# Layer 0 of a two-layer cross-attention kernel: the loop over 16 rows rewritten as a pipeline of 64 slots

## The chip, the cores and the metric

The kernel runs on one core of a Trainium2 chip. The metric is the device time of one execution in microseconds (us). Before the change the median of three runs is 3668.63 us (3665.51 to 3671.3).

The core has five engines that run their own instruction lists and meet only at semaphores: PE (TensorE, matrix products into PSUM), DVE (VectorE), ACT (ScalarE), POOL (GpSimd, which touches SBUF only) and SP (SyncE, which issues most DMAs).

## The reference

Sixteen rows of 512 tokens by 512 features go through two layers. The change concerns layer 0, a cross-attention against 77 context tokens with 16 heads of 32 features:

```python
q = (x @ Wq + bq);  k = (ctx @ Wk + bk);  v = (ctx @ Wv + bv)      # 16 heads of 32
scores = q k^T / sqrt(32)
scores = 0.5 * (scores * mask) + 0.5 * scores                       # = scores * (0.5 + 0.5 mask)
attn = softmax(clip(scores, -50, 50))                               # over 77 keys
resid = x + (attn v) @ Wo + bo
y = (resid - mean) * rsqrt(var + 1e-5) * gamma + beta
```

Layer 1 is a Mamba-2 block, which begins with a root-mean-square norm of y, and a second cross-attention of 8 heads. Everything is float32.

## The kernel before

The program is four stages, one after the other, with a barrier of all engines between two: `keys_values` (keys and values of both layers from the context, into scratch tensors in HBM), `layer0`, `mamba`, and the second attention. Names in the profile lose the digit of the layer, so `l_x` belongs to layer 0 in the second stage and to layer 1 in the fourth.

A product that has to be near float32 is made as three products of fp32r parts (`mm3`, L90 to L93): each operand is split into a high part (a copy to fp32r) and a low part (what the copy lost). Plain float32 matrix products are used where operands are small.

`layer0` works on one row of 512 tokens at a time. Feature tile m (4 of them, 128 features) holds 4 heads.

- X: the transposed row `x_in` (1 MB) is loaded in one DMA. Two of its four tiles are rounded on DVE (L501) and two on ACT (L403); POOL makes the low parts (L599).
- A, first half: PE makes the query of a tile in 12 products; ACT adds the bias and rounds (L412), DVE makes the low part (L511).
- A, second half: per head, PE makes scores in 3 products; the keys lie in a zero-padded tile of 128 partitions, split into high and low as well. DVE multiplies by the mask factor (L519) and clips (L521), and ACT takes the exponential (L418), 77x512 each.
- B: per tile, PE multiplies probabilities by values (L352) and by ones for the sums (L356), four heads side by side in column groups. The reciprocal comes from exp(-ln) on ACT (L425, L428) with one Newton step on DVE (L528, L530), and DVE scales (L534). ACT and POOL split the context (L434, L605). PE projects each 128-token tile in 12 products, DVE adds x and bo (L556; POOL has added bo to x in L608) and takes mean and variance (L558 to L561).
- C and R: inverse roots of the variance and of the mean square as Ln and Exp on ACT, with four small DVE steps each (`refine`, L489 to L495). DVE normalises (L574), POOL applies gamma and beta (L633, L635), ACT squares and sums (L460).

The order of the work on every engine is written out by hand: `turns` steps the stages' generators by the letters of `ORDER`, with `LAGS` rows between the stages. An engine executes its list in that order and waits in it.

```python
LAGS = {"X": 0, "K": 0, "V": 1, "A": 1, "B": 2, "C": 3, "R": 4}
ORDER = "BBCBBBAAAABBBAARAAABBBABAAAXVAAAAABBAAAAAABBAAAACBBBBAVAAAABCAAAAAAAK"
```

Of the kernel before, what the change touches and what calls it, by code (L numbers as in the profile page):

```python
# [5 lines left out]
F32 = mybir.dt.float32  # L6
# [6 lines left out]
P = 128  # L13
# [94 lines left out]
def keys_values(nc, a, scratch):  # L108
    with ExitStack() as ctx:
# [25 lines left out]
        k0_biased, k0_high, k0_low, k1_ready = s.one("k0_biased"), s.one("k0_high"), s.one("k0_low"), s.one("k1_ready")  # L135
        k0h_stored, k0l_stored, k1_stored = s.dma("k0h_stored"), s.dma("k0l_stored"), s.dma("k1_stored")
# [7 lines left out]
        def tensor_program(e):  # L144
            w = Waiter(e)
            for b in range(rows):
# [8 lines left out]
                for l in range(2):  # L155
                    w.wait_ge(x_copied, b)
                    w.wait_ge(wk_loaded[l])
                    w.wait_ge(k1_ready if l else k0_biased, b - 1)
                    for m in range(KT):
                        for k in range(KT):  # L160
                            last = e.matmul(ps[:, 2 + l, m * KV_TILE:(m + 1) * KV_TILE],
                                            wk[l][:, k, m * P:(m + 1) * P], x_f[:, k, :], start=(k == 0), stop=(k == KT - 1))
                    last.then_inc(k_summed[l].sem, 1)

        @block.scalar
        def scalar_program(e):
# [11 lines left out]
            for t in range(rows + 1):  # L178
# [16 lines left out]
        def vector_program(e):  # L195
# [7 lines left out]
            for t in range(rows + 1):  # L203
# [4 lines left out]
                if b >= 0:  # L208
# [18 lines left out]
        def sync_program(e):  # L227
# [15 lines left out]
            for t in range(1, rows + 1):  # L243
# [12 lines left out]
            for stored in (k0h_stored, k0l_stored, k1_stored, *v_stored):  # L256
                w.wait_ge(stored, rows - 1)


def layer0(nc, a, scratch, rows):  # L260
    with ExitStack() as ctx:
# [6 lines left out]
        xs = [sb(f"x{h}", [P, KT, S], F32R) for h in "hl"]  # L268
        qs = [sb(f"q{h}", [P, KT, S], F32R) for h in "hl"]
        kp = [sb(f"k{h}", [P, H0, C], F32R) for h in "hl"]  # L270
        v = sb("v", [C, D])
        m_in, mf = sb("m_in", [C, S]), sb("mf", [C, S])
        sc = sb("sc", [C, 4, S])
        pt = sb("pt", [C, H0, S])
        lg, rd, nr = sb("lg", [P, 2, S]), sb("rd", [P, 2, S]), sb("nr", [P, 2, S])
        cn = sb("cn", [P, 2, S])
        cs = [sb(f"c{h}", [P, KT, S], F32R) for h in "hl"]
        xb = sb("xb", [P, TQ, D])
        res = sb("res", [P, TQ, D])
        y = sb("y", [P, TQ, D])  # L280
        sq = sb("sq", [P, D])
        st, mv = sb("st", [P, TQ, 6]), sb("mv", [P, TQ, 2])
        var, rstd, tmp = sb("var", [P, TQ]), sb("rstd", [P, TQ]), sb("tmp", [P, TQ])
# [3 lines left out]
        raw = {"wq": res, "wo": y}  # L287

# [6 lines left out]
        xT_loaded, keys_loaded, mask_loaded = s.dma("xT_loaded"), s.dma("keys_loaded", 2 * HPT), s.dma("mask_loaded")
        values_loaded, x_loaded = s.dma("values_loaded"), s.dma("x_loaded")
        x_high_even, x_high_odd, x_low = s.one("x_high_even", 2), s.one("x_high_odd", 2), s.one("x_low", KT)
        factor = s.one("factor")
        q_summed, q_high, q_low = (s.one(n, KT) for n in ("q_summed", "q_high", "q_low"))
        scored, masked, clipped, exped = (s.one(n, H0) for n in ("scored", "masked", "clipped", "exped"))  # L300
        weighed, logged, guessed, corrected, inverse, divided = (s.one(n, KT) for n in ("weighed", "logged", "guessed", "corrected", "inverse", "divided"))
        c_high, c_low, x_biased = (s.one(n, KT) for n in ("c_high", "c_low", "x_biased"))
        projected, summed, stats, means = (s.one(n, TQ) for n in ("projected", "summed", "stats", "means"))
        var_ready, rstd_log, rstd_guess, rstd_step = s.one("var_ready"), s.one("rstd_log"), s.one("rstd_guess"), s.one("rstd_step", 4)
        normed, scaled, shifted, squared = (s.one(n, TQ) for n in ("normed", "scaled", "shifted", "squared"))
        rms_ready, rinv_log, rinv_guess, rinv_step = s.one("rms_ready"), s.one("rinv_log"), s.one("rinv_guess"), s.one("rinv_step", 4)
        y_stored, rinv_stored = s.dma("y_stored"), s.dma("rinv_stored")
# [5 lines left out]
        def banks(m):  # L313
            return 4 + 2 * (m % 2)

        @block.tensor
        def tensor_program(e):
            w = Waiter(e)

            def scores(b):  # L320
                for m in range(KT):
                    for k in range(KT):
                        w.wait_ge(x_low, b, k)
                        w.wait_ge(wq_low, 0, k)
                        w.wait_ge(masked, b - 1, 12 + m)
                        last = mm3(e, ps[:, m, :], [w_[:, k, m * P:(m + 1) * P] for w_ in wq], [x_[:, k, :] for x_ in xs], k == 0, k == KT - 1)
                    last.then_inc(q_summed.sem, 1)
                    yield
                    yield
                for h in range(H0):  # L330
                    m = h // HPT
                    w.wait_ge(q_low, b, m)
                    if h < 4:
                        w.wait_ge(q_low, b, h)
                    else:
                        w.wait_ge(masked, b, h - 4)
                    if h == 0:
# [1420 lines left out]
```

## Time and profile before

| | |
|---|---|
| median of 3 runs | 3668.63 us |
| the profiled execution, its own time | 3669.98 us |
| its span, first to last instruction | 3668.2 us |
| stage 1, keys and values | 0 to 159.8 us |
| stage 2, layer 0 | 159.8 to 1014.2 us |
| stage 3, Mamba | 1014.2 to about 3008 us |
| stage 4, second attention | about 3008 to 3668.2 us |
| busy share of the span: PE, DVE, ACT, POOL | 90%, 68%, 37%, 36% |

The shares are averages over four stages with different limits, so the stage of the change is read by itself. Busy time counts instructions on an engine; a busy PE is pipelined and not at its peak for that. Waits are given by the engine that waited and the instruction that released it.

### The profile page before, as it was taken

How to read it: one execution, taken by the hardware profiler on the slowest of the kernel's cores; microseconds unless marked ns; L12 is line 12 of the kernel's file. 1: busy time of each engine (PE TensorE's matmuls, PEld its weight loads, DVE VectorE, ACT ScalarE, POOL GpSimd, SP SyncE). 2: the span in 40 equal slices, each digit the busy share in tenths (PEclk: the TensorE clock that was granted, in tenths of full speed). 3: DMA queues.
4: the chain of work that ended last, by engine and by line, in shares of the span. 5: the costliest groups of instructions: out<-in, count | busy, mean ns of one | idle time of the engine just before them, and what ended most of it. 6: DMA issues, size and time to landing. Idle time of an engine off the chain costs nothing. (4 is left out here: it accounts for less than half of the span.)

```text
span 3668.2 us, 48486 instructions
## 1 busy us (share of the span) xinstructions
PE 3311.9 (90%) x17352; PEld 2340.3 (64%) x17352; DVE 2484.9 (68%) x4631; ACT 1373.7 (37%) x3106; POOL 1307.1 (36%) x1167
## 2 busy tenths in 40 slices
PE   8799988898639999999999999999999967999998
PEld 7655555555327766676667766776667645777776
DVE  2289999999748766776667666875677636666643
ACT  2244444444323222222222222222222216766663
POOL 0045556555514433453335333443344311111110
PEclk9899999999769999999999999999999978999999
DMA  4422222222131222222122212122222234444522
GB/s 134 143 71 65 77 73 77 83 70 72 48 111 62 89 64 65 81 70 79 59 76 67 84 62 76 61 90 61 68 77 74 70 114 142 138 154 134 171 79 94
DMA packets 204848, 319.54 MB, mean 87 GB/s; under 512 B 82992, under 2 KB 83248, under 8 KB 202048
## 3 DMA queue, kind: packets, MB, share of 16 engines
q1 hardware_dynamic: 199056, 315.63, 27.3%
q8 instruction: 138, 2.26, 0.3%
q10 hardware_dynamic: 5552, 0.82, 0.2%
q14 instruction: 102, 0.84, 0.1%
HBM read 235.52 MB, written 80.84 MB: 86 GB/s over the span
## 5 line engine op out<-in xcount | busy, mean ns | idle before, releaser
L91 PE MATMUL mb_ps<-mb_yh,mb_wih 128*128 128x512 f32 x1216 | 516.6, 425 | 8.9 <-ACT mb_g L995 3.8
L93 PE MATMUL mb_ps<-mb_yh,mb_wil 128*128 128x512 f32 x1216 | 483.2, 397 | 0.0
L92 PE MATMUL mb_ps<-mb_yl,mb_wih 128*128 128x512 f32 x1216 | 481.0, 396 | 0.0
L1057 DVE SCALAR_TENSOR_TENSOR mb_cv<-mb_ps,mb_cw,mb_cv 128x511 f32<-128x511 f32 (+2 forms) x480 | 359.1, 748 | 179.3 <-ACT mb_cv L1010 122.9
L943 PE MATMUL mb_ps<-mb_wo,mb_u 128*128 128x512 f32 x1024 | 453.3, 596 | 3.2 <-POOL mb_u L1222 3.2
L1210 POOL TENSOR_TENSOR mb_xw<-mb_xp,mb_lm 128x192 f32<-128x192 f32 x256 | 131.5, 514 | 826.5 <-DVE mb_xp L1139 826.5
L943 PEld LDWEIGHTS mb_ps<-mb_wo,mb_u 128*128 128x128 f32 x1024 | 193.9, 191 | 224.3 <-issue 216.7
L1214 POOL TENSOR_TENSOR mb_gm<-mb_lm,mb_g 128x512 f32<-128x512 f32 x256 | 328.7, 1284 | 0.0
L1134 DVE TENSOR_TENSOR_SCAN mb_lm<-mb_de,mb_ps 128x512 f32<-128x512 f32 x256 | 298.3, 1206 | 3.5 <-POOL mb_xw L1210 3.5
L91 PEld LDWEIGHTS mb_ps<-mb_yh,mb_wih 128*128 128x128 f32 x1216 | 229.9, 189 | 73.3 <-DVE mb_cv L1057 11.1
L93 PEld LDWEIGHTS mb_ps<-mb_yh,mb_wil 128*128 128x128 f32 x1216 | 229.9, 189 | 55.8
L92 PEld LDWEIGHTS mb_ps<-mb_yl,mb_wih 128*128 128x128 f32 x1216 | 231.0, 190 | 51.4 <-issue 7.2
L1654 POOL TENSOR_TENSOR l_sc<-l_sc,l_rs 128x616 f32<-128x616 f32 x64 | 77.9, 1217 | 516.2 <-DVE l_rs L1632 516.2
L91 PE MATMUL l_ps<-l_woh,l_ch 128*128 128x512 f32 x512 | 216.9, 424 | 38.1 <-DVE l_cn L534 33.1
L1222 POOL TENSOR_TENSOR mb_u<-mb_yw,mb_sz 128x512 f32<-128x512 f32 x128 | 166.7, 1302 | 237.2 <-DVE mb_yw L1172 237.2
L91 PE MATMUL l_ps<-l_xh,l_wqh 128*128 128x512 f32 x512 | 217.6, 425 | 21.8 <-POOL l_xl L599 20.3
L418 ACT ACTIVATE l_pt<-l_sc 77x512 f32<-77x512 f32 x256 | 161.7, 632 | 193.5 <-DVE l_sc L521 193.5
L1139 DVE TENSOR_TENSOR mb_xp<-mb_ps,mb_dtT 128x512 f32<-128x512 f32 x128 | 86.1, 672 | 217.8 <-PE mb_ps L898 217.8
L1034 ACT ACTIVATE mb_sq<-mb_u 128x512 f32<-128x512 f32 x112 | 70.8, 632 | 389.2 <-POOL mb_u L1222 389.2
L92 PE MATMUL l_ps<-l_wol,l_ch 128*128 128x512 f32 x512 | 212.5, 415 | 0.0
L93 PE MATMUL l_ps<-l_woh,l_cl 128*128 128x512 f32 x512 | 212.3, 415 | 0.0
L1013 ACT ACTIVATE mb_xs<-mb_cv 128x512 f32<-128x512 f32 x128 | 80.9, 632 | 347.2 <-DVE mb_cv L1057 347.2
(221 smaller groups left out, 7127.7 us busy)
## 6 DMA issues: line engine op xcount, KB each, us to landing
mb_de<-scratch_decay SPq DMA_DIRECT2D x128, 512.0 KB
mb_pb<-scratch_prefix SPq DMA_DIRECT2D x256, 128.0 KB, 3.1
l_x_in<-in_xT SPq DMA_DIRECT2D x16, 1024.0 KB, 7.3
l_xb<-in_x SPq DMA_DIRECT2D x16, 1024.0 KB, 5.4
scratch_y<-l_y SPq DMA_DIRECT2D x16, 1024.0 KB, 3.9
mb_y<-scratch_y SPq DMA_DIRECT2D x64, 256.0 KB, 4.4
scratch_o<-mb_o SPq DMA_DIRECT2D x64, 256.0 KB, 2.0
l_o_in<-scratch_o SPq DMA_DIRECT2D x64, 256.0 KB, 5.3
```

Source lines behind the costliest of these rows:

```text
L91: e.matmul(out, w[0], x[0], start=start, stop=False)
L92: e.matmul(out, w[0], x[1], start=False, stop=False)
L93: return e.matmul(out, w[1], x[0], start=False, stop=stop)
L418: e.activation(pt[:, h, :], sc[:, h % 4, :], ACT.Exp).then_inc(exped.sem, 1)
L943: last = e.matmul(ps[:, 5 + q % 2, :], u[:, k, q * P:(q + 1) * P], wo[:, k, :], start=(k == 0), stop=(k == MI - 1))
L1013: e.activation(xs[:, f, :], cv[:, n, :], ACT.Silu).then_inc(x_ready.sem, 1)
L1057: e.scalar_tensor_tensor(out=cv[:, ring, n:S], in0=ps[:, bank, 0:S - n], scalar=cw[:, j, k:k + 1], in1=cv[:, ring, n:S], op0=ALU.mult, op1 ...
L1134: e.tensor_tensor_scan(lm[:, j, :], de[:, m % 2, j, :], ps[:, EYES, :], 0.0, ALU.mult, ALU.add).then_inc(l_ready.sem, 1)
L1139: e.tensor_tensor(xp[:, m % 2, :, :].rearrange("p c (j d) -> p c j d", j=2), ps[:, 2, :].rearrange("p (c j d) -> p c j d", c=TQ, j=2), dtT ...
L1210: e.tensor_tensor(xw[:, n, :, cols], xp[:, n, 0:TQ - 1, cols], lm[:, j, P - 1:(TQ - 1) * P:P].unsqueeze(2).broadcast_to([P, TQ - 1, 64]), ...
L1214: e.tensor_tensor(gm[:, n, j, :], lm[:, j, :], g[:], ALU.mult).then_inc(gm_ready.sem, 1)
L1222: e.tensor_tensor(u[:, m, :], yw[:], sz[:, m % 3, :], ALU.mult).then_inc(u_ready.sem, 1)
```

## The change

In stage 1 layer 0's keys are no longer split: one addition of the bias on DVE gives `k0s`, and one DMA stores it (before: an addition, a copy on ACT, a subtraction on DVE and two stores).

`layer0` is now one loop over slots t. Each slot carries one (row, tile) item i = 4 * row + tile of every step, and steps of the chain stand a fixed number of slots behind each other: query 0, score and mask 1, weigh 2, divide 3, project 7, root 8, normalise 12, square 13. What was per head is per tile now:

- Scores: the keys of a tile lie unpadded on 128 partitions, and four plain float32 products of 32 partitions each go to four row groups and four PSUM banks. Query and keys are not split, so DVE's L511 and eight products per tile are gone.
- Mask, clip and exponential take a tile's four heads in one instruction of 77x2048, in place.
- Rounding of x and normalising move from DVE to ACT (normalising as an activation with scale and shift), the root steps from DVE to POOL, which also makes the shift.
- `x_in`, y and x are moved in pieces of 256 KB, several rings get longer, and PSUM banks for query, values, sums and output become single.

```diff
+    SLOTS = rows * KT
+    MASK, WEIGH, DIVIDE, PROJECT, ROOT, NORM, SQUARE = 1, 2, 3, 7, 8, 12, 13
+    QR, PR, XR, RR, YR = 2, 2, 4, 6, 4
...
-        LAGS = {"X": 0, "K": 0, "V": 1, "A": 1, "B": 2, "C": 3, "R": 4}
-        ORDER = "BBCBBBAAAABBBAARAAABBBABAAAXVAAAAABBAAAAAABBAAAACBBBBAVAAAABCAAAAAAAK"
...
-                    mm3(e, ps[0:C, h % 4, :], [k_[:, h, :] for k_ in kp], [q_[:, m, :] for q_ in qs]).then_inc(scored.sem, 1)
+                w.wait_ge(q_ready, i)
+                w.wait_ge(masked, i - 1)
+                for j in range(HPT):
+                    part = slice(j * HD0, (j + 1) * HD0)
+                    done = e.matmul(ps[0:C, j, :], kt[part, b % 2, m, :], qt[part, i % QR, :], start=True, stop=True)
...
+            for t in range(END):
+                if 0 <= t - MASK < SLOTS:
+                    score(t - MASK)
+                if t < SLOTS:
+                    query(t)
+                if 0 <= t - PROJECT < SLOTS:
+                    project(t - PROJECT)
+                if 0 <= t - WEIGH < SLOTS:
+                    weigh(t - WEIGH)
...
+            for t in range(END):
+                if 0 <= t - DIVIDE < SLOTS:
+                    guess(t - DIVIDE)
+                if 0 <= t - SQUARE < SLOTS:
+                    square(t - SQUARE)
+                if KT + t < SLOTS:
+                    split_x(KT + t)
...
+                    w.wait_ge(q_summed, t)
+                    w.wait_ge(scored, t - QR)
+                    e.activation(qt[:, t % QR, :], ps[:, QUERY, :], ACT.Identity, bias=bq[:, t % KT:t % KT + 1]).then_inc(q_ready.sem, 1)
+                if 0 <= t - NORM < SLOTS:
+                    normalise(t - NORM)
...
+                    w.wait_ge(divided, t - DIVIDE)
+                    w.wait_ge(projected, last(b - 2))
+                    e.activation(cs[0][:, b % 2, m, :], cn[:], ACT.Copy).then_inc(c_high.sem, 1)
+                if 0 <= t - MASK < SLOTS:
+                    i = t - MASK
+                    w.wait_ge(clipped, i)
+                    e.activation(pt[:, i % PR, :, :], pt[:, i % PR, :, :], ACT.Exp).then_inc(exped.sem, 1)
...
+            def add_rest(i):
+                b, q = divmod(i, TQ)
+                w.wait_ge(projected, i)
+                w.wait_ge(x_biased, i)
...
+                    w.wait_ge(normed, i)
...
+                    e.tensor_tensor(y[:, i % YR, :], y[:, i % YR, :], gamma[:], ALU.mult).then_inc(scaled.sem, 1)
...
+                    e.tensor_tensor(xb[:, i % XR, :], xb[:, i % XR, :], bo[:], ALU.add).then_inc(x_biased.sem, 1)
```

In PE's slot `project` waits until the residual before it has been added (`summed`), and `weigh` for the exponential of its own item and the division of the item before. ACT's `guess` is the Ln and Exp of the sums, `split_x` there the high part of x and on POOL the low part. DVE's and POOL's slots are shown next.

How the lists stand against each other is shown for DVE and POOL. DVE before, at the place where a row's first scores start (`l_ql` low query, `l_nr` and `l_cn` the division, `l_sc` scores, `l_xh` rounded x):

```order
L511 SCALAR_TENSOR_TENSOR l_ql<-l_ps,l_bq,l_qh 128x512
L528 TENSOR_TENSOR l_nr<-l_ps,l_rd 128x512
L530 SCALAR_TENSOR_TENSOR l_nr<-l_nr,l_rd 128x512
L534 SCALAR_TENSOR_TENSOR l_cn<-l_ps,l_nr 128x512
L519 TENSOR_TENSOR l_sc<-l_ps,l_mf 77x512
L521 TENSOR_SCALAR l_sc<-l_sc 77x512
L528 TENSOR_TENSOR l_nr<-l_ps,l_rd 128x512
L530 SCALAR_TENSOR_TENSOR l_nr<-l_nr,l_rd 128x512
L534 SCALAR_TENSOR_TENSOR l_cn<-l_ps,l_nr 128x512
L519 TENSOR_TENSOR l_sc<-l_ps,l_mf 77x512
L521 TENSOR_SCALAR l_sc<-l_sc 77x512
L501 CAST l_xh<-l_x_in 128x512 x2
```

DVE after, one whole slot in the middle of the stage (`l_pt` the scores of four heads, `l_res` the residual, `l_mv` its statistics):

```order
L498 TENSOR_TENSOR l_pt<-l_ps,l_mf 77x2048
L477 TENSOR_TENSOR l_nr<-l_ps,l_rd 128x512
L479 SCALAR_TENSOR_TENSOR l_nr<-l_nr,l_rd 128x512
L482 SCALAR_TENSOR_TENSOR l_cn<-l_ps,l_nr 128x512
L504 TENSOR_SCALAR l_pt<-l_pt 77x2048
L466 TENSOR_TENSOR l_res<-l_ps,l_xb 128x512
L468 BN_STATS l_st<-l_res 128x6
L471 MEMSET l_spare 1x1
L472 BN_AGGR l_mv<-l_st 128x2
```

Four mask and clip pairs per tile became one pair, the low query and the rounding of x left the engine, and the residual stands at the end of every slot instead of in a block per row.

POOL before, from one row to the next (`l_cl` low context, `l_xb` x plus bo, `l_xl` low x):

```order
L605 TENSOR_TENSOR l_cl<-l_cn,l_ch 128x512
L608 TENSOR_TENSOR l_xb<-l_xb,l_bo 128x512
L599 TENSOR_TENSOR l_xl<-l_x_in,l_xh 128x512 x4
L633 TENSOR_TENSOR l_y<-l_y,l_gamma 128x512
L635 TENSOR_TENSOR l_y<-l_y,l_beta 128x512
```

POOL after, a slot with the root of the variance (one in four has it):

```order
L538 TENSOR_SCALAR l_var<-l_mv 128x4
L548 TENSOR_TENSOR l_cl<-l_cn,l_ch 128x512
L554 TENSOR_TENSOR l_y<-l_y,l_gamma 128x512
L556 TENSOR_TENSOR l_y<-l_y,l_beta 128x512
L528 TENSOR_TENSOR l_xl<-l_x_in,l_xh 128x512
L563 TENSOR_TENSOR l_xb<-l_xb,l_bo 128x512
L517 TENSOR_TENSOR l_tmp<-l_rstd 128x4
L519 TENSOR_TENSOR l_tmp<-l_tmp,l_var 128x4
L521 TENSOR_SCALAR l_tmp<-l_tmp 128x4
L523 TENSOR_TENSOR l_rstd<-l_rstd,l_tmp 128x4
L568 TENSOR_SCALAR l_shift<-l_mv 128x4
L571 TENSOR_TENSOR l_shift<-l_shift,l_rstd 128x4
```

The five large operations per tile are the same in number, but they now stand in one fixed sequence in every slot, with x plus bo last, and the small root steps are new on this engine.

## Rows read from the trace of the kernel before

**Rows 1.** Stretches: length; PE, PEld, DVE, ACT, POOL busy (count); PE clock, DMA share, GB/s
```profile
0.00:159.77 159.77, 141.36 (x968) 125.60 (x968) 36.79 (x63) 30.34 (x53) 0.20 (x4) 1.00 0.42 124
159.77:1014.24 854.47, 723.38 (x3328) 443.82 (x3328) 745.92 (x1305) 393.39 (x745) 453.56 (x323) 0.92 0.24 75
300.00:900.00 600.00, 535.82 (x2465) 331.95 (x2458) 553.83 (x958) 285.59 (x541) 339.61 (x240) 0.94 0.24 74
```

**Rows 2.** Longest wait of DVE from 300 to 900 us (total, times, longest)
```profile
DVE l_ql L511 <- ACT l_qh L412: 23.9, 24, 1.6
```

**Rows 3.** Timeline: first matmul of stage 2, loads of x for rows 1 and 15
```profile
174.35 0.80 PE L91 MATMUL l_ps<-l_xh,l_wqh 128*128 128x512 f32 x1 [20.33 <-POOL l_xl L599]
...
178.22 0.40 SPq L653 DMA_DIRECT2D l_x_in<-in_xT  x1
...
875.12 0.43 SPq L653 DMA_DIRECT2D l_x_in<-in_xT  x1
```

**Rows 4.** DVE by line over the whole span: busy us, mean ns | idle before
```profile
L519 DVE TENSOR_TENSOR l_sc<-l_ps,l_mf 77x512 f32<-77x512 f32 x256 | 173.2, 676 | 0.0
L530 DVE SCALAR_TENSOR_TENSOR l_nr<-l_nr,l_rd 128x512 f32<-128x512 f32 x64 | 72.0, 1124 | 2.2
L1168 DVE TENSOR_TENSOR mb_yw<-mb_ps,mb_pb 128x384 f32<-128x384 f32 x128 | 70.8, 553 | 24.0 <-PE mb_ps L925 24.0
```

**Rows 5.** Line 521 by itself: shortest/median/longest ns
```profile
L521 DVE TENSOR_SCALAR l_sc<-l_sc x256: 422/424/811, 190.4 to 956.9; 77x512 f32<-77x512 f32 x128
```

**Rows 6.** Timeline of DVE near the end of stage 2: one residual, the next
```profile
981.35 0.69 DVE L556 TENSOR_TENSOR l_res<-l_ps,l_xb 128x512 f32<-128x512 f32 x1 [5.86 <-PE l_ps L93]
...
984.40 0.69 DVE L556 TENSOR_TENSOR l_res<-l_ps,l_xb 128x512 f32<-128x512 f32 x1 [1.41 <-PE l_ps L93]
```

**Rows 7.** Timeline of PE: values, queries after them; scores of stage 4
```profile
904.83 1.04 PE L352 MATMUL l_ps<-l_pt,l_v 77*32 77x512 f32 x8
...
906.66 0.50 PE L91 MATMUL l_ps<-l_xh,l_wqh 128*128 128x512 f32 x1
...
912.15 0.39 PE L93 MATMUL l_ps<-l_xh,l_wql 128*128 128x512 f32 x1
...
3063.82 1.12 PE L1391 MATMUL l_ps<-l_km,l_qt 64*128 64x77 f32 x16
```

**Rows 8.** ACT by line over the whole span
```profile
L428 ACT ACTIVATE l_rd<-l_lg 128x512 f32<-128x512 f32 x64 | 40.5, 632 | 2.0
L460 ACT ACTIVATE l_sq<-l_y 128x512 f32<-128x512 f32 x64 | 40.2, 628 | 13.9 <-POOL l_y L635 9.8
L460 ACT ACTIVATION_READ_ACCUMULATOR l_sq<-l_y 128x1 f32 x64 | 11.9, 186 | 0.0
L1507 ACT ACTIVATE l_xn<-l_h,l_shift,l_rstd 128x512 f32<-128x512 f32 x64 | 51.5, 804 | 3.9 <-DVE l_shift L1567 3.9
L753 ACT ACTIVATE mb_wih<-mb_raw,mb_nw 128x2320 fp32r<-128x2320 f32 x4 | 8.6, 2217 | 19.3 <-DMA mb_nw<-in_norm 19.3
```

**Rows 9.** POOL by line over the whole span
```profile
L1214 POOL TENSOR_TENSOR mb_gm<-mb_lm,mb_g 128x512 f32<-128x512 f32 x256 | 328.7, 1284 | 0.0
L1210 POOL TENSOR_TENSOR mb_xw<-mb_xp,mb_lm 128x192 f32<-128x192 f32 x256 | 131.5, 514 | 826.5 <-DVE mb_xp L1139 826.5
L635 POOL TENSOR_TENSOR l_y<-l_y,l_beta 128x512 f32<-128x512 f32 x64 | 93.1, 1454 | 5.0
```

**Rows 10.** Timeline of POOL and DVE where the two meet
```profile
513.62 1.28 POOL L633 TENSOR_TENSOR l_y<-l_y,l_gamma 128x512 f32<-128x512 f32 x1
513.78 1.68 DVE L530 SCALAR_TENSOR_TENSOR l_nr<-l_nr,l_rd 128x512 f32<-128x512 f32 x1
514.99 1.63 POOL L635 TENSOR_TENSOR l_y<-l_y,l_beta 128x512 f32<-128x512 f32 x1
```

**Rows 11.** Two stretches of 5 us, columns as in the first group
```profile
510.00:515.00 5.00, 4.48 (x27) 2.59 (x28) 4.38 (x6) 3.02 (x5) 4.84 (x5) 1.00 0.00 0
525.00:530.00 5.00, 2.87 (x8) 1.92 (x9) 4.35 (x8) 2.38 (x5) 4.38 (x3) 0.78 0.59 218
```

More of the change, by code:

```diff
@@ L295, in layer0 @@
[L295 to L305, printed above, removed]
@@ new lines, in layer0 @@
+        x_high, x_low = s.one("x_high"), s.one("x_low")
+        keys_loaded, values_loaded = ([s.dma(f"{n}{i}_loaded") for i in range(2)] for n in ("keys", "values"))
+        mask_loaded, factor = s.dma("mask_loaded"), s.one("factor")
+        q_summed, q_ready, scored, masked, clipped, exped = (s.one(n) for n in ("q_summed", "q_ready", "scored", "masked", "clipped", "exped"))
+        weighed, logged, guessed, corrected, inverse, divided = (s.one(n) for n in ("weighed", "logged", "guessed", "corrected", "inverse", "divided"))
@@ L318, in tensor_program @@
             w = Waiter(e)
[L320 to L337, printed above, removed]
-                        w.wait_ge(keys_loaded, b)
-                    mm3(e, ps[0:C, h % 4, :], [k_[:, h, :] for k_ in kp], [q_[:, m, :] for q_ in qs]).then_inc(scored.sem, 1)
-                    yield
-                    yield
@@ L383, in tensor_program, with score @@
-            turns(ORDER, LAGS, rows, A=scores, B=values_out)
+            def score(i):
+                b, m = divmod(i, KT)
+                w.wait_ge(keys_loaded[b % 2], b // 2)
+                w.wait_ge(q_ready, i)
[3 more added lines that the diff above has]
+                    done = e.matmul(ps[0:C, j, :], kt[part, b % 2, m, :], qt[part, i % QR, :], start=True, stop=True)
+                done.then_inc(scored.sem, 1)
@@ L469, in scalar_program, with split_x, guess @@
-            turns(ORDER, LAGS, rows, X=load_split, A=scores, B=values_out, C=normalise)
+            e.preload_act_table_set("natural_log_exp_and_others")
+            def split_x(i):
+                b, k = divmod(i, KT)
+                w.wait_ge(xT_loaded[k], b)
+                w.wait_ge(q_summed, last(b - 2))
+                e.activation(xs[0][:, b % 2, k, :], x_in[:, k, :], ACT.Copy).then_inc(x_high.sem, 1)
+            def guess(i):
+                w.wait_ge(weighed, i)
+                w.wait_ge(inverse, i - 1)
+                e.activation(rd[:], ps[:, TOTAL, :], ACT.Ln).then_inc(logged.sem, 1)
+                w.wait_ge(logged, i)
+                e.activation(rd[:], rd[:], ACT.Exp, scale=-1.0).then_inc(guessed.sem, 1)
@@ new lines, in normalise, with square @@
+            def normalise(i):
+                b, q = divmod(i, TQ)
+                w.wait_ge(shift_ready, b)
+                w.wait_ge(wo_low, KT - 1)
+                w.wait_ge(y_stored[i % YR], i // YR - 1)
+                w.wait_ge(squared, i - YR)
+                e.activation(y[:, i % YR, :], res[:, i % RR, :], ACT.Identity, bias=shift[:, q:q + 1], scale=rstd[:, q:q + 1]).then_inc(normed.sem, 1)
+            def square(i):
+                b, q = divmod(i, TQ)
+                w.wait_ge(rms_ready, b - 1)
+                w.wait_ge(shifted, i)
+                w.wait_ge(squared, i - 1)
+                e.activation(sq[:], y[:, i % YR, :], ACT.Square, scale=D ** -0.5, accum_out=ms[:, q:q + 1]).then_inc(squared.sem, 1)
@@ new lines, in root @@
+            def root(b, v_, y_, ready, log, guess_):
+                w.wait_ge(ready, b)
+                e.activation(y_[:], v_[:], ACT.Ln).then_inc(log.sem, 1)
+                w.wait_ge(log, b)
+                e.activation(y_[:], y_[:], ACT.Exp, scale=-0.5).then_inc(guess_.sem, 1)
+            for k in range(KT):
+                split_x(k)
+                w.wait_ge(wq_loaded[k])
+                e.activation(wq[0][:, k, :], raw["wq"][:, k, :], ACT.Copy, scale=HD0 ** -0.5).then_inc(wq_high.sem, 1)
@@ L690, in sync_program @@
+            for n in range(YR):
+                w.wait_ge(y_stored[n], SLOTS // YR - 1)
             w.wait_ge(rinv_stored, rows - 1)
```

549 lines of the change are left out of this document (219 added, 330 removed).

## The prediction

> **What bounds the kernel now.** The shares of the whole span (PE 90%, DVE 68%) mix four stages, so I first read busy time by stretch. Stage 2, the only one that the change rewrites, lasts 854.5 us. In its middle 600 us DVE is busy 553.8 us, 92%, and PE 535.8 us, 89% [rows 1]. The waits decide between these two: in the same 600 us DVE's longest wait, in total, is 23.9 us for ACT [rows 2], 4% of the stretch; most of the rest of its idle time is the few hundredths between one instruction and the next. DVE bounds the stage; PE only looks busy since its matmuls overlap. The loads of x for rows 1 and 15 stand 696.9 us apart, so a row takes 49.8 us and a feature tile 12.45 us [rows 3]. That is the number to beat: the new loop has one tile per slot.
>
> **The change, engine by engine, per slot.** DVE: the mask product takes 0.676 us for 512 columns; a product of the same kind takes 0.553 for 384, so a column costs 0.96 ns [rows 4] and 2048 columns 0.676 + 1.47 = 2.15 us, against four times 0.676. I take 2.2. The clip takes 0.422 us when undisturbed [rows 5], less than 512 columns at the mask's slope: from above four clips, 1.69; from below half the mask's slope, 0.422 + 0.74 = 1.16. I take 1.2, since its low time already shows the half slope. The first and last step of the division cost as much as the mask before, 0.68 each, the step between them from 0.68 up to its mean of 1.12, with POOL's disturbance [rows 4]. Residual and statistics take 1.64 us from start to end (981.35 to 984.40 less a wait of 1.41) [rows 6]. The sum is 2.2 + 1.2 + 2.5 + 1.64, with a quarter of a mask factor (0.2) and gaps (0.3) about 8.0 us, where 745.9 / 64 = 11.7 us stand now [rows 1]. Removed are the low query, half of x's rounding, normalising and the root steps.
>
> PE: query and projection are 12 products each. 24 of them run from 906.66 to 912.15 on 23 steps, 0.239 us apiece, 2.9 us per twelve; the eight products with values and ones take 1.83 us [rows 7]. Scores are the open cost, because no row shows four row groups at once. From below: four column groups of the same float32 width need 1.83 / 2 = 0.9 us. From above: if the groups don't overlap, four times that, 3.6 us. Nearest is stage 4, where eight float32 products (16 records, two to a product) in pairs of row groups take 1.12 us for 77 columns each; in proportion to 512 columns that would be 0.93 us a product, which is what one costs without overlap, but those products load 128 columns of weights for 77 columns of data, which may set their pace [rows 7]. I take 0.9, since the column groups are nearest in width. PE then needs 2.9 + 2.9 + 1.8 + 0.9 = 8.5 us per slot.
>
> The Trainium skill (TensorE: Matmul & The Clock Gate, Measured speedup vs the span model) states 3.07 times for four row groups of 512 columns; by it scores cost 3.6 / 3.07 = 1.2 us, an estimate. No run here shows it.
>
> ACT: Ln and Exp of the sums, the high parts of x and context and the query's bias cost about 0.63 each, the square 0.63 + 0.19, normalising with scale and shift 0.80. The exponential of 2048 columns lies on the line from 512 (0.632) and 2320 columns (2.217): 1.9 us [rows 8]. Sum 6.7 us. POOL: five operations of 128x512, 1.28 us undisturbed and up to 1.45 in layer 0, so 6.4 to 7.3 us. A root step on 128x4 is not in the trace: from below the slope of 128x512 to 128x192, 2.4 ns per column, leaves under 0.1 us, from above stands the 0.51 of 128x192 [rows 9]. I take 0.15; twelve per row are 0.45 us per slot (1.5 at most).
>
> No engine needs more than 8.5 us. But a slot is not the busiest engine, because the lists chain it. The order of each engine's list gives one lap that runs through two slots:
> ACT normalises (0.80); POOL does gamma, beta, low x and last x plus bo; DVE, which stands waiting for that, adds the residual and takes statistics (1.64), masks the next item (2.2), divides and clips; ACT takes its exponential (1.9), then, now in the slot after next, Ln and Exp (1.27), square (0.82), high x (0.63), the query's bias (0.63), and normalises again.
> POOL's and DVE's parts must be laid side by side, because the trace shows them excluding each other: DVE's 0.69 us step began at 513.78, POOL's product ended at 514.90, DVE's step at 515.46, and POOL's next product, begun at 514.99, took 1.63 us instead of 1.28 [rows 10]. In the new slot that step (0.55 of holding) and the clip (1.1) both fall into POOL's four operations: 4 x 1.25 + 1.65 = 6.65 us. DVE in turn waits for POOL's running product, so division and clip take 3.8 instead of 3.4 us. Lap: 0.80 + 6.65 + 1.64 + 2.2 + 3.8 + 1.9 + 1.27 + 0.82 + 0.63 + 0.63 = 20.3 us, 10.2 per slot. The mask factor in every fourth slot pushes x plus bo back by 0.4, so 10.3 on average.
>
> The Trainium skill (SBUF — State Buffer, Who interferes with whom) says that a DVE instruction with two SBUF inputs or in a two-port mode and a POOL instruction exclude each other for their whole length. Rows 10 agree. Without it, at four of POOL's mean durations of layer 0 (4 x 1.45 = 5.8 for the 6.65), the lap would be 19.5 us, 9.7 per slot; with it 10.2, as above.
>
> A second lap leaves through PE: query, bias, normalise, POOL, residual, mask, division, values, scores, query: 2.9 + 0.63 + 0.80 + 6.65 + 1.64 + 2.2 + 2.4 + 1.83 + 0.9 = 19.95, nearly as long. So PE, too, waits about 1.7 us in each slot, before the products with values.
>
> Whole stage: the first matmul stands 14.6 us after the start now [rows 3], behind all weights and 1 MB of x. x and Wq now come in alternating quarters: I take 8 us (0 to 10 gained). Slots 0 to 11 lack the late steps: about 5, 4.5, 6, then four of 7.3 (exponential, Ln and Exp, division, clip) and five of 8.7 (PE), 89 in all. Slots 12 to 59 at 10.3 are 494. Slots 60 to 63 have no low x on POOL, 9.6 each, 38. What is left after slot 63 is three slots of about 8, four of POOL's 4.4, then the last row's root, four pairs of gamma and beta (10.5), square, root, a store and the barrier: 69. Sum 8 + 89 + 494 + 38 + 69 = 698, against 854.5: 156 us less.
>
> Stage 1 loses a copy and a subtraction per block, but PE is busy 141.4 of its 159.8 us, DVE only 36.8 and ACT 30.3 [rows 1]: PE hides them, I count nothing (0 to 2 us). SP's list gets more, smaller DMAs; each is issued several slots ahead of its use, and its waits (low x, residual) are for events of earlier slots, so nothing there is late. Stages 3 and 4 stay.
>
> The profiled execution took 3669.98 us (span 3668.2, 1.8 around it), 1.4 above the median. 3670 - 156 = 3514.
>
> **Rivals.** (a) The laps are shorter than I think, because POOL runs ahead where I let it wait, and the busiest engine sets the slot: 8.6 us. For it speaks that the lap rests on the places of a dozen steps in four lists, and one of them put a slot too late by me would break it; against it that x plus bo is last in POOL's slot and DVE waits for it. 48 x 1.7 = 82 less: about 3432.
> (b) Row groups don't overlap, or POOL's root steps are as slow as 0.5 us. With scores at 3.6 the second lap is 22.7 us, 11.3 per slot, 48 us more: 3562. Root steps alone cost the slots with a root some 2 us, 32 x 2 = 64 at most: 3578. Stage 4's pairs speak for it, the column groups against.
> (c) Slower than before: PE's clock. Where PE waited twice in 10 us it was granted 0.78 in the 5 us from 525 [rows 11], the lower level in part of them; now PE waits in every slot. At 1.2 GHz all the way PE needs 2 x 8.5 = 17 us per slot and the kernel some 3900. It turns slower than before from a slot of about 12.8, which is 1.2 GHz for over half the stage. Against it: with one wait of 1.5 us the 5 us from 510 kept 1.00 [rows 11], and one such wait per 10 us is what I expect.
> (d) The change moves nothing, since another engine was the true bound: DVE's 23.9 us of waits in 600 speak against it.
>
> **How the numbers follow.** Chances: forecast (slots of 9.7 to 11, 3485 to 3548) 0.62, (a) 0.15, (b) 0.18, (c) 0.04, (d) 0.01. The range reaches to (a) and (b): 3435 to 3585; the drain and the fill, sketched to 15 us, lie within. A measurement of this kernel can tell about 0.2% from no change, 7 us; all cases but the last two lie far beyond: faster 0.95, same 0.01, slower 0.04.
>
> **What would show it.** Right: stage 2 near 698 us; slots of 10.3; DVE waiting 1 to 2 us per slot for POOL's x plus bo; PE waiting for the division before values; four score products starting within hundredths of each other and done in 0.9 to 1.2 us; PE's clock at or above 0.92. Wrong: DVE without waits (a DVE operation is dearer than its slope), PE without waits (scores serial), POOL's small steps above 0.3 us, or granted clocks near 0.5 in most slots.

## The result and the profile after

The changed kernel takes 3547.8 us (median of 4 runs, 3536.7 to 3556.5) against 3669.1 for the kernel before: a ratio of 0.967 (95% interval 0.964 to 0.9697), 121 us less. Forecast were 156 less, 3514 us. The profiled execution took 3547.0 us, its span 3545.2.

By stretch (columns as in [rows 1]):

```profile
0.00:159.69 159.69, 141.43 (x968) 125.66 (x968) 29.99 (x52) 24.03 (x42) 0.20 (x4) 1.00 0.37 108
159.69:889.18 729.49, 591.41 (x3072) 341.60 (x3072) 502.36 (x601) 416.28 (x649) 509.23 (x513) 0.92 0.27 84
...
300.00:350.00 50.00, 45.25 (x226) 25.17 (x224) 34.24 (x42) 29.41 (x44) 34.54 (x35) 0.90 0.24 73
450.00:700.00 250.00, 215.43 (x1176) 127.98 (x1174) 193.84 (x229) 156.65 (x248) 202.32 (x202) 1.00 0.28 91
```

Stage 1 is as long as before (159.69 for 159.77), though DVE and ACT have less to do there. All of the gain is in stage 2: 729.5 for 854.5 us. There DVE's busy time falls from 745.9 to 502.4 us, and in the middle, 450 to 700, no engine is busy more than 86% of the time: no engine's load is the bound. The waits of that stretch (engine and line that waited, what released it: total us, times, longest) show a ring:

```profile
ACT l_ch L439 <- DVE l_cn L482: 59.5, 24, 2.7
DVE l_res L466 <- issue: 53.0, 25, 2.5
...
PE l_ps L339 <- DVE l_cn L482: 34.3, 24, 1.4
POOL l_y L554 <- ACT l_y L390: 30.5, 25, 2.2
ACT l_pt L443 <- DVE l_pt L504: 21.2, 25, 0.9
...
ACT l_qt L424 <- PE l_ps L93: 10.5, 25, 0.4
```

DVE, PE and POOL wait once in each of the 25 slots: DVE 2.1 us before the residual (L466), PE 1.4 us before the values (L339), POOL 1.2 us before gamma. ACT waits at three places, the last of them (L424) for PE's last query product. One slot in the timeline, from mask to mask (DVE, ACT, POOL; start, duration in us):

```profile
503.00 2.29 DVE L498 TENSOR_TENSOR l_pt<-l_ps,l_mf 77x2048 f32<-77x2048 f32 x1
...
503.62 0.69 ACT L424 ACTIVATE l_qt<-l_ps,l_bq 128x512 f32<-128x512 f32 x1 [0.43 <-PE l_ps L93]
...
504.21 0.81 ACT L390 ACTIVATE l_y<-l_res,l_shift,l_rstd 128x512 f32<-128x512 f32 x1
...
505.09 1.29 POOL L554 TENSOR_TENSOR l_y<-l_y,l_gamma 128x512 f32<-128x512 f32 x1 [2.17 <-ACT l_y L390]
...
506.46 1.60 POOL L556 TENSOR_TENSOR l_y<-l_y,l_beta 128x512 f32<-128x512 f32 x1
...
507.58 1.56 DVE L504 TENSOR_SCALAR l_pt<-l_pt 77x2048 f32<-77x2048 f32 x1
...
508.02 2.26 POOL L528 TENSOR_TENSOR l_xl<-l_x_in,l_xh 128x512 fp32r<-128x512 f32 x1
...
510.24 1.27 POOL L563 TENSOR_TENSOR l_xb<-l_xb,l_bo 128x512 f32<-128x512 f32 x1
...
511.61 0.69 DVE L466 TENSOR_TENSOR l_res<-l_ps,l_xb 128x512 f32<-128x512 f32 x1 [2.46 <-issue]
...
513.16 2.27 DVE L498 TENSOR_TENSOR l_pt<-l_ps,l_mf 77x2048 f32<-77x2048 f32 x1
```

ACT's normalised tile starts POOL's run of four; it ends with x plus bo at 511.51, and DVE's residual starts 0.1 us later. The profile puts that wait down to "issue", but what DVE waited for is read from the clock: from slot 12 to 63 the start follows the end of L563 by 0.1 us every time. That run takes 6.42 us (505.09 to 511.51); low x takes 2.26 us instead of 1.28, because DVE's clip runs beside it: in the slots of this stage where no clip does, low x takes 1.26 to 1.30 us.

### The profile page after: what moved, and what is told of

It reads as the page before. It is cut to its first block and busy times, and to the rows that moved or that the text cites. A ratio compares the mean times of both kernels' runs of the same rounds, so it can differ in the third digit from the quotient of the medians.

```text
span 3545.2 us, 47208 instructions
## 1 busy us (share of the span) xinstructions
PE 3180.9 (90%) x17096; PEld 2239.1 (63%) x17096; DVE 2235.6 (63%) x3916; ACT 1393.1 (39%) x2999; POOL 1363.7 (38%) x1357
## 5 line engine op out<-in xcount | busy, mean ns | idle before, releaser
L91 PEld LDWEIGHTS mb_ps<-mb_yh,mb_wih 128*128 128x128 f32 x1216 | 230.1, 189 | 73.2 <-DVE mb_cv L996 11.1
L91 PE MATMUL l_ps<-l_woh,l_ch 128*128 128x512 f32 x512 | 206.3, 403 | 16.7 <-DVE l_res L466 12.7
L92 PE MATMUL l_ps<-l_xl,l_wqh 128*128 128x512 f32 x512 | 206.7, 404 | 0.0
L93 PE MATMUL l_ps<-l_xh,l_wql 128*128 128x512 f32 x512 | 206.0, 402 | 0.0
L92 PE MATMUL l_ps<-l_wol,l_ch 128*128 128x512 f32 x512 | 204.2, 399 | 0.0
```

Source lines behind the costliest of these rows:

```text
L91: e.matmul(out, w[0], x[0], start=start, stop=False)
L92: e.matmul(out, w[0], x[1], start=False, stop=False)
L93: return e.matmul(out, w[1], x[0], start=False, stop=stop)
```

## The experiments

In the table, "slot" is the mean distance of 12 consecutive masks (DVE's line with l_mf), numbers 13 to 25 and 37 to 49 of the 64; all times are set against the kernel before, 3666 to 3667 us in these runs and 3669 in those of the changed kernel.

| kernel | median us | ratio, 95% interval | slot 13 to 25 | slot 37 to 49 |
|---|---|---|---|---|
| changed | 3547.8 | 0.964 to 0.9697 | 10.89 | 10.18 |
| x plus bo first | 3456.5 | 0.9416 to 0.9444 | 8.79 | 8.79 |
| one row group | 3660.5 | 0.9978 to 0.9997 | 12.00 | 12.04 |
| clip first | 3666.9 | 0.9991 to 1.001 | 12.69 | 12.54 |
| double root | 3551.2 | 0.9678 to 0.9711 | 10.89 | 10.37 |
| filled | 3543.9 | 0.9653 to 0.9681 | 10.20 | 10.18 |
| clip first, filled | 3585.6 | 0.9766 to 0.9799 | 10.81 | 10.81 |
| start and end | 3446.8 | 0.9389 to 0.9418 | 8.79 | 8.79 |
| query first | 3445.3 | 0.9383 to 0.9408 | 8.79 | 8.79 |
| two products | 3461.1 | 0.9426 to 0.9457 | 9.13 | 9.10 |
| two products, filled | 3438.1 | 0.9366 to 0.9391 | 8.51 | 8.50 |

### x plus bo first

```diff
+                if 0 <= t - PROJECT < SLOTS:
...
+                    e.tensor_tensor(xb[:, i % XR, :], xb[:, i % XR, :], bo[:], ALU.add).then_inc(x_biased.sem, 1)
                 if 0 <= t - DIVIDE - 1 < SLOTS:
...
                     split_x(KT + t)
-                if 0 <= t - PROJECT < SLOTS:
...
-                    e.tensor_tensor(xb[:, i % XR, :], xb[:, i % XR, :], bo[:], ALU.add).then_inc(x_biased.sem, 1)
```

> POOL does x plus bo first in its slot instead of last, so that DVE's residual no longer waits for it. Theory (the two-slot lap through POOL's last operation and DVE's residual sets the slot of 10.2 us): the lap is cut, the slot falls to what the busiest engine needs with its port waits, 8.7 to 9.2 us, 48 slots save 48 to 70 us, about 3490 us; DVE's wait before the residual (2.1 us per slot) is gone. Rival (an engine's own load or the port that DVE and POOL share sets the slot): the same instructions are there, so the slot stays near 10.2 and the time within 10 us of 3548.

Measured: 3456.5 us, 91 less than the changed kernel, with the same instructions. Slots of 8.79. In 450 to 700:

```profile
450.00:700.00 250.00, 247.40 (x1374) 144.31 (x1373) 240.70 (x263) 179.75 (x285) 225.50 (x227) 1.00 0.32 101
```

PE is now busy 99%, DVE 96%. DVE's wait before the residual is gone from the list of waits; what is left of DVE's is 4.4 us for scores in 250. No load explains the 1.4 us that a slot lost: per slot PE is busy 8.8 us in the changed kernel and 8.7 here, DVE 7.9 and 8.5, POOL 8.2 and 7.9. So the lap through POOL's last operation was what set 10.2. What is left is nearly PE's load (8.68 in an undisturbed slot): PE waits 2.6 us in these 250. The gain is 20 us larger than the best I expected: besides 48 slots, the disturbed ones below and the end (67.3 us after the last mask's start instead of 73.8) gained too.

### One row group

```diff
                 for j in range(HPT):
                     part = slice(j * HD0, (j + 1) * HD0)
+                    part = slice(0, HD0)
                     done = e.matmul(ps[0:C, j, :], kt[part, b % 2, m, :], qt[part, i % QR, :], start=True, stop=True)
```

> All four score products of a slot read the same 32 partitions (rows of the first head; so the scores of the other three heads are left out), hence one row group of TensorE instead of four. Theory (row groups overlap, and a second lap through PE is nearly as long as the first): scores take about 3.5 us instead of 1.03, the lap through PE grows by 2.5 us to 22.5, the slot to 11.2, about 48 us more: near 3595 us. Rival (PE has slack that takes it up, or row groups don't overlap): time within 10 us of 3548.

Measured: 3660.5 us, 113 more, more than twice what was expected, and slots of 12.0 instead of 11.2. PE (first two columns start and duration; x8 are the records of four products):

```profile
514.33 3.65 PE L320 MATMUL l_ps<-l_qt,l_kt 32*77 32x512 f32 x8
517.91 0.50 PE L91 MATMUL l_ps<-l_xh,l_wqh 128*128 128x512 f32 x1
518.24 0.39 PE L92 MATMUL l_ps<-l_xl,l_wqh 128*128 128x512 f32 x1
...
519.13 0.63 PE L92 MATMUL l_ps<-l_xl,l_wqh 128*128 128x512 f32 x1
...
522.35 0.39 PE L91 MATMUL l_ps<-l_woh,l_ch 128*128 128x512 f32 x1
```

```profile
514.00:518.00 4.00, 4.00 (x13) 1.15 (x9) 1.33 (x2) 2.36 (x5) 3.75 (x8) 1.00 0.40 127
518.00:522.00 4.00, 4.00 (x11) 3.19 (x12) 3.89 (x7) 0.00 (x0) 0.77 (x1) 0.59 0.50 151
...
450.00:700.00 250.00, 250.00 (x998) 134.59 (x997) 154.19 (x192) 132.23 (x208) 155.06 (x166) 0.92 0.23 76
```

The four products take 3.58 us (514.33 to 517.91) one after the other. In the changed kernel they take 1.03 (a start at 499.48, the first query product at 500.51), 3.5 times less: row groups do overlap. The Trainium skill (TensorE: Matmul & The Clock Gate, Measured speedup vs the span model) gives 3.07 times for four row groups of 512 columns; the trace does better. The theory's direction holds, its size does not: PE, busy 100%, became the bound itself (8.6 + 2.55 = 11.1 us at full clock), and after the products on a quarter of its rows the granted clock fell to 1.2 GHz (products of 0.63 instead of 0.39) for some eight products in every two slots, though PE had not paused. 11.1 us at a mean clock of 0.92 is 12.1.

### Clip first

```diff
-                if 0 <= t - DIVIDE < SLOTS:
-                    divide(t - DIVIDE)
                 if 0 <= t - MASK < SLOTS:
                     i = t - MASK
                     w.wait_ge(masked, i)
                     e.tensor_scalar(pt[:, i % PR, :, :], pt[:, i % PR, :, :], CLAMP, -CLAMP, ALU.min, ALU.max).then_inc(clipped.sem, 1)
...
+                if 0 <= t - DIVIDE < SLOTS:
+                    divide(t - DIVIDE)
```

> DVE clips before it divides. Theory: the first lap (mask, division, clip, exponential) loses the division's 2.5 us, 17.9 us, but the second lap (mask, division, values on PE) gains the clip, 1.3 to 1.6 us, 21.3 us: slot 10.6, about 15 to 25 us more, near 3568 us. Rival (DVE's load or the shared port sets the slot): same sum of work, no change within 10 us of 3548.

Measured: 3666.9 us, 119 more; slots of 12.5, where my lap said 10.6: 1.9 us more per slot. PE's rows and its clock show why:

```profile
507.95 1.94 PE L339 MATMUL l_ps<-l_pt,l_v 77*32 77x512 f32 x8 [3.64 <-DVE l_cn L482]
...
511.52 2.00 PE L319 MATMUL l_ps<-l_qt,l_kt 32*77 32x512 f32 x8
...
519.85 1.06 PE L339 MATMUL l_ps<-l_pt,l_v 77*32 77x512 f32 x8
...
521.70 1.10 PE L319 MATMUL l_ps<-l_qt,l_kt 32*77 32x512 f32 x8
```

```profile
450.00:700.00 250.00, 206.59 (x961) 112.28 (x960) 157.67 (x185) 127.05 (x201) 151.49 (x161) 0.84 0.23 73
```

After a wait of 3.64 us the same products take 1.94 and 2.00 us instead of 1.06 and 1.10: PE stands at 1.2 GHz (granted 0.50 from 508 to 512). Since PE lies on this lap, the slower products should make the next wait. The next two kernels test that.

### Filled, and clip first, filled

```diff
                     project(t - PROJECT)
+                    if t < SLOTS:
+                        w.wait_ge(q_ready, t)
+                        for n in range(6):
+                            e.matmul(ps[:, QUERY, :], wo[0][:, 0, 0:P], wo[0][:, 1, :], start=True, stop=True)
                 if 0 <= t - WEIGH < SLOTS:
```

> The changed kernel, with six more products of 512 columns (their result is never used) on TensorE between projection and values, where it waits for the division. Theory (slots 12 to 27 take 10.9 us instead of 10.18 because TensorE, after its waits, runs its work at 1.2 GHz for a while): TensorE waits less, the clock stays at 1.00, these slots fall to 10.2, 10 to 15 us less than 3548, near 3536; the settled slots stay at 10.2. Rival (TensorE's own work or loads set those slots): six products are 1.4 us more per slot, 48 slots up to 67 us more, 3560 to 3615.

> The kernel that clips first (3667 us, slots of 12.5 instead of the 10.6 worked out from the lap at full clock), with eight more unused products of 512 columns on TensorE between projection and values. Theory (the lap is 10.6 at full clock, and the other 1.9 us are TensorE's work at 1.2 GHz after waits of 3.6 us): the clock rises from 0.84 to near 1.00 and the slot falls to 10.6 to 11, 75 to 95 us less, near 3580 though more is computed. Rival (the order alone makes the lap 12.5): the clock may rise, but the slot stays or grows by up to 1.9, 3660 to 3760.

(Where the clip is first, the fill is `range(8)`.) Measured: 3543.9 and 3585.6 us. With eight useless products more per slot the kernel that clips first is 81 us faster, its slot falls from 12.5 to 10.81, and the clock goes from 0.84 to 1.00:

```profile
450.00:700.00 250.00, 243.57 (x1300) 151.99 (x1296) 175.24 (x214) 146.41 (x234) 169.96 (x185) 1.00 0.26 83
```

So the lap is 10.8 at full clock (10.6 expected), and the clock was the rest. In the changed kernel the same fill takes slots 13 to 25 from 10.89 to 10.20, with the clock there 1.00 where the changed kernel's own row of 300 to 350 has 0.90:

```profile
300.00:350.00 50.00, 49.87 (x266) 31.09 (x258) 38.15 (x47) 31.01 (x48) 39.85 (x37) 1.00 0.30 95
```

Its time falls by only 4 us, which the runs of the changed kernel (3537 to 3556) don't tell from nothing: the fill also lengthens slots 8 to 11, where PE had no wait to fill (10.07 for 8.67, 5.6 us). That the fill shortens the disturbed slots is shown; a gain of 10 us in the whole is not.

### Double root

```diff
+                for n in range(2):
...
+                    e.tensor_tensor(t_[:], y_[:], y_[:], ALU.mult).then_inc(step.sem, 1)
...
+                    e.tensor_tensor(y_[:], y_[:], t_[:], ALU.mult).then_inc(step.sem, 1)
```

> Each root on POOL takes two Newton steps, eight small operations instead of four, 32 times. Theory: an operation costs 0.2 us; the steps stand behind x plus bo in POOL's slot, the next slot begins with a wait for ACT (1.2 us mean), so most of the 0.8 us hides: 0 to 10 us more, near 3552 us. Rival (POOL is the bound): 32 x 0.8 us is 26 us more or above, 3574 us.

Measured: 3551.2 us, 3 more, within the spread of the runs and within the theory's 0 to 10. The steps cost 0.2 us each:

```profile
L520 POOL TENSOR_TENSOR l_tmp<-l_rinv 128x4 f32<-128x4 f32 x12 | 2.4, 198 | 0.5
L524 POOL TENSOR_SCALAR l_tmp<-l_tmp 128x4 f32<-128x4 f32 x24 | 4.6, 193 | 2.1
```

One slot in four grows from 10.0 to 10.23 once they have settled (the 10.37 of the table holds one disturbed slot of 12.1: in this profiled execution, the slowest of the four, slots settle only after number 38); the rest hides before gamma. POOL's load was not the bound.

### Start and end, and query first

```diff
+        def out_bank(i):
+            return OUT if i < SLOTS - TQ else i - (SLOTS - TQ)
...
-                w.wait_ge(summed, i - 1)
+                w.wait_ge(summed, i - 1 if b < rows - 1 else SLOTS - TQ - 1)
...
+                if t >= SLOTS and t - NORM < SLOTS:
+                    gamma_beta(e, w, t - NORM)
...
-            w.wait_ge(bq_loaded)
-            e.tensor_scalar(bq[:], bq[:], HD0 ** -0.5, None, ALU.mult).then_inc(bq_scaled.sem, 1)
             for k in range(KT):
                 split_weight("wq", k, wq, wq_loaded, wq_high, wq_low, HD0 ** -0.5)
+            w.wait_ge(bq_loaded)
+            e.tensor_scalar(bq[:], bq[:], HD0 ** -0.5, None, ALU.mult).then_inc(bq_scaled.sem, 1)
```

(`gamma_beta`, gamma and beta of one item, stands here in DVE's list; POOL's has it up to slot 63.) The second kernel also puts, in slots 0 to 3, ACT's bias of the query before the rounding of the next row's x and of Wo, and DVE's mask before Wo's low part.

> x plus bo first on POOL (3456 us), and beside it: the query's bias is scaled after the low parts of Wq instead of before them; from slot 64 on DVE does gamma and beta instead of POOL and ACT normalises before it squares; the last row's four projections go to four banks of PSUM instead of waiting for one. Theory (the 7.5 and 8 us by which start and drain exceeded the prediction are these waits): first mask 4 us earlier, 736 to the end of the stage 10 to 20 us shorter, together near 3438. Rival (the start waits for DMAs anyway, the drain for its longest chain): under 5 us, 3452.

> The kernel with the new start and end (3447 us), and in the first four slots ACT adds the query's bias before it rounds the next row's x and Wo, DVE masks before it takes Wo's low part. Theory (the first query products were done at 176.3, their bias stood till 180.25 behind a rounding of x that waits for its DMA): the first mask stands 4 us earlier and the first slots lose waits of the same kind, 4 to 8 us less, near 3441. Rival (the start hangs on the DMAs of x and Wo all the same, since slot 4 and 7 need them): the first mask is earlier, but the mask of slot 11 is not, 3447 within 2.

Measured: 3446.8 us, 10 less than with x plus bo first (18 expected). The end did it: from the last mask (736.32) to Mamba's first load (791.13) 54.8 us, where the kernel without it has 67.3 (735.61 to 802.94). The start gained nothing: the first mask stands 22.4 us after the stage's first load (160.95 to 183.31), 22.6 in the kernel without it, although the first product now stands at 7.1 (168.07) instead of 14.0. Scaling bq was only one of two things that ended together. ACT shows the other:

```profile
179.20 0.63 ACT L389 ACTIVATE l_xh<-l_x_in 128x512 fp32r<-128x512 f32 x1 [5.20 <-DMA l_x_in<-in_xT]
179.73 0.61 ACT L433 ACTIVATE l_woh<-l_y 128x512 fp32r<-128x512 f32 x1
180.25 0.67 ACT L438 ACTIVATE l_qt<-l_ps,l_bq 128x512 f32<-128x512 f32 x1
```

The query's bias stands behind the rounding of the next row's x, which waits 5.2 us for its DMA. With the bias ahead of it:

```profile
175.81 0.69 ACT L435 ACTIVATE l_qt<-l_ps,l_bq 128x512 f32<-128x512 f32 x1 [2.95 <-PE l_ps L93]
176.90 0.63 ACT L389 ACTIVATE l_xh<-l_x_in 128x512 fp32r<-128x512 f32 x1 [0.40 <-DMA l_x_in<-in_xT]
```

Measured for query first: 3445.3 us. The first mask then stands 19.5 us after the first load (159.85 to 179.34), the mask of slot 12 114.4 (to 274.27) instead of 118.8 (160.95 to 279.77). That is 4.4 us in the trace; the medians, 1.5 us apart, can't tell the two kernels apart.

### Two products, and two products, filled

```diff
+def mm2(e, out, w, x, start=True, stop=True):
+    e.matmul(out, w[0], x[0], start=start, stop=False)
+    return e.matmul(out, w[0], x[1], start=False, stop=stop)
```

(It takes the place of `mm3` in query and projection; x plus bo is first. The fill is `range(4)`.)

> x plus bo first on POOL, and query and projection with two products per tile instead of three (the low part of the weights is left out): TensorE has 8 products, 1.9 us, less per slot. If TensorE alone set the slot of 8.79 us it could fall to 7; theory (by its own load DVE is right behind, busy 48.1 of 50 us, with its waits for the shared port): the slot falls to 8.4 at best, 10 to 20 us less than 3456, or not at all where TensorE then waits so long that its clock falls.

> The kernel with two products per tile instead of three in query and projection (the low part of the weights is left out; 3461 us, slots between 7.7 and 10.7, 9.1 on average), with four unused products of 512 columns on TensorE between projection and values. Theory (these slots go up and down because TensorE, now waiting for the division, falls to 1.2 GHz in every second or third): the clock stays at 1.00 and the slot falls to DVE's own 8.3 to 8.5, 25 to 40 us less, near 3430. Rival (DVE and POOL, who hold each other up, make the 9.1): clock higher, but the slot within 0.2 of 9.1, 3450 to 3475.

Measured: 3461.1 us, 5 more than with all three products, which the two intervals can't tell from nothing; filled with four of the eight it had lost, 3438.1, 23 less (25 to 40 expected). The stretch of 450 to 700 without and with the fill:

```profile
450.00:700.00 250.00, 213.50 (x1116) 108.66 (x1114) 219.50 (x258) 172.96 (x275) 216.49 (x221) 0.90 0.31 99
```

```profile
450.00:700.00 250.00, 232.49 (x1287) 128.88 (x1284) 238.03 (x272) 182.74 (x293) 232.95 (x234) 0.99 0.33 103
```

With less to do PE waits, its clock falls to 0.90 and slots of 7.7 change with slots of 10.7. With the fill the clock is 0.99 and the slot 8.5, as the theory had it (8.3 to 8.5). DVE, busy 95%, would be the next bound; no run tests that.

## Why the prediction was right, and where 34 us went

**The mechanism.** The forecast's lap was 20.3 us for two slots; the settled slots (37 to 49) take 10.18, a lap of 20.36. Its waits stand where it put them: DVE before the residual, PE before the values. That a lap and not a load makes the slot is shown by moving one POOL operation (91 us), which no sum of busy time would foresee. Rival (a) is therefore what the kernel does without that wait: 8.6 there, 8.79 measured. Rival (b) fell: four scores take 1.03 us (0.9 taken), a root step 0.2 (0.15 taken); the run on one row group shows its price (more than was given for it). The time itself, 3548, lies at the upper edge of the 3485 to 3548 that the forecast gave its own case.

**Which lap, and some luck.** The forecast summed two laps: 20.3 us through DVE's clip and ACT's exponential, and 19.95 through PE. They part at DVE's division and meet again at ACT's query bias (L424). There ACT waits for PE's last query product, 0.42 us in every settled slot (10.5 us in 25 times; the row at 503.62). So the lap through PE is the one that takes 20.36, and the other has 0.42 us to spare: 19.94. The forecast had the two the other way round, one 0.4 too long, the other 0.4 too short (query 3.1 us for 2.9, division 2.6 for 2.4, scores 1.03 for 0.9), so that the slot of 10.2 came out is in part luck. What the forecast's case rests on stands, since POOL's four and the residual lie on both laps. The runs agree: the lap through PE with a clip of 1.22 us on it is 21.6 us, 10.8 per slot, and clip first, filled takes 10.81.

**Terms of the laps.** Rows of 450 to 700, mean ns of one before the last bar:

```profile
L498 DVE TENSOR_TENSOR l_pt<-l_ps,l_mf 77x2048 f32<-77x2048 f32 x25 | 56.8, 2272 | 0.0
L528 POOL TENSOR_TENSOR l_xl<-l_x_in,l_xh 128x512 fp32r<-128x512 f32 x24 | 54.1, 2256 | 0.0
L443 ACT ACTIVATE l_pt<-l_pt 77x2048 f32<-77x2048 f32 x25 | 47.8, 1913 | 21.2 <-DVE l_pt L504 21.2
L556 POOL TENSOR_TENSOR l_y<-l_y,l_beta 128x512 f32<-128x512 f32 x25 | 39.9, 1594 | 2.0
L504 DVE TENSOR_SCALAR l_pt<-l_pt 77x2048 f32<-77x2048 f32 x24 | 37.6, 1565 | 0.0
L563 POOL TENSOR_TENSOR l_xb<-l_xb,l_bo 128x512 f32<-128x512 f32 x25 | 33.3, 1331 | 0.0
L554 POOL TENSOR_TENSOR l_y<-l_y,l_gamma 128x512 f32<-128x512 f32 x25 | 32.4, 1296 | 30.5 <-ACT l_y L390 30.5
```

Mask 2.27 (2.2 taken), exponential 1.91 (1.9 taken; the line between its two rows, rightly read, gives 1.98), POOL's four 1.30 + 1.59 + 2.26 + 1.33 = 6.48 (6.65). The clip takes 1.21 at its shortest (1.2 taken) and 1.57 on average beside POOL. So what was taken for 2048 columns held within 4%, and the exclusion of DVE and POOL was sized right: low x, the one operation beside the clip, is 0.98 us longer than alone, beta 0.3. The rule of the Trainium skill (SBUF — State Buffer, Who interferes with whom) that was weighed there agrees with these rows.

**The step that was off** is the sum over the whole stage, 698 for 729.5 us (stages 3 and 4 together take 2656.0 us for 2654.0). All of it lies outside the settled slots. In the trace (DVE's scaling of bq and PE's first product; masks number 1, 12, 60 and 64; the next stage's first load):

```profile
172.28 0.66 DVE L485 TENSOR_SCALAR l_bq<-l_bq 128x4 f32<-128x4 f32 x1 [21.34 <-DMA l_bq<-in_bq]
...
173.59 0.80 PE L91 MATMUL l_ps<-l_xh,l_wqh 128*128 128x512 f32 x1 [19.73 <-DVE l_wql L452]
...
182.22 2.27 DVE L498 TENSOR_TENSOR l_pt<-l_ps,l_mf 77x2048 f32<-77x2048 f32 x1
...
276.57 2.29 DVE L498 TENSOR_TENSOR l_pt<-l_ps,l_mf 77x2048 f32<-77x2048 f32 x1 [0.99 <-PE l_ps L319]
...
777.97 2.27 DVE L498 TENSOR_TENSOR l_pt<-l_ps,l_mf 77x2048 f32<-77x2048 f32 x1
...
815.43 2.27 DVE L498 TENSOR_TENSOR l_pt<-l_ps,l_mf 77x2048 f32<-77x2048 f32 x1
...
889.18 2.07 SPq L709 DMA_DIRECT2D mb_raw<-in_Win  x4
```

- To the first mask: 22.5 us; the forecast's 8 to the first product, 5 for the query and 1 for the scores make 14. Of the 8.5 too few, 5.9 lie before the first product, which stands at 13.9 and not at 8: DVE takes the low parts of Wq behind the scaling of bq, and that waits for its DMA until 172.28. So for these first loads the forecast's "nothing there is late" was wrong. Moving the scaling (start and end) brought the first product to 7.1 and the mask no earlier, since the query's bias then stood behind a rounding that waits for its DMA; with that order changed too (query first) the mask came 3 us earlier, at 19.5.
- From there to slot 12: 94.35 us, where the forecast's terms make 83 (those of slots 0 to 11 add up to 88, not 89). Nine of the 11 lie in the first three slots, 7.8, 9.0 and 10.1 us for 4.5, 6 and 7.3; the last four take 8.7 as forecast. PE is granted 0.71 from 160 to 200 and 0.86 from 200 to 250 in this kernel; how much of the 11 is clock and how much waiting was not separated.
- Slots 12 to 59: 501.4 us for 494. The last 32, settled, cost 0.1 less each than forecast; the first 16 take 175.7 us, 0.8 more each than settled ones, 13 us, at a clock of 0.90 (276 to 450). With the fill, at a clock of 1.00, they take 165.2: 10.5 of the 13 us go with the clock.
- Slots 60 to 63: 37.5 for 38. After them 73.8 for 69; 12.5 us of the end hung on gamma and beta on POOL, on the order of squaring and normalising, or on the single output bank, which were changed together.

Rival (c), the clock, I had weighed as all or nothing, a slot of 17 us. It came as a part: some 10 us in this kernel, and 81 of the 119 us that the kernel loses that clips first, with 1.2 us more on the lap through PE.

Stage 1 lost a copy and a subtraction per block for nothing, as forecast (0.1 us).

## What to carry to other kernels

In a loop that is pipelined over several engines' lists, sum the longest lap through them before any engine's load: the operation that another engine waits for belongs first in its engine's slot, not last, and moving it can be worth as much as the rest of the change (91 us beside 121). Where TensorE is on such a lap, a wait can cost twice, in itself and in the clock after it, so less work on TensorE can gain nothing (3461 for 3456 us) and unused products can gain much (3667 to 3586, 3461 to 3438). Where two laps come out within 0.4 us of each other, look in the trace at the place where they meet: what the engine waits for there tells which is the longer. A model of the lap at full clock holds only while the granted clock in its rows is 1.00. Sum a pipeline's start and end from its first loads and its last rows with the same care as a slot: they were 24 of the 31 us by which the stage was off here.

## What the runs showed of the hardware that was not expected

- The clock fell under a TensorE that the profile shows busy throughout: after 3.6 us of products on 32 of 128 partitions, products took 0.63 instead of 0.39 us for 3.4 us (518.7 to 522.1), granted 0.59 from 518 to 522. The mean of 450 to 700 is 0.92.
- Waits of 1.4 us in every slot of 10.2 left the granted clock at 1.00 for 250 us and more, while in the slots just before, with waits of 3.0 us in every second one, it was 0.90. Such slots lasted to number 28 in the profiled execution of 3547 us and to 38 in that of double root, 3562 us. That their number makes the spread of the runs (3537 to 3556 here, 3540.5 to 3545.5 with the fill) fits, but is not shown.
- A POOL operation of 128x4 takes 0.2 us, next to 1.28 for 128x512: more than the slope between 128x192 and 128x512 leaves [rows 9].
